# Ordering a graph's edges by source: an in-lane sort sent in groups of four, instead of placed single records

## The chip, the cores and the metric

The kernel runs on one core of a Trainium2 chip. The metric is the device time of one execution in microseconds (us). Engines: TensorE (PE, with its weight load PEld), VectorE (DVE), ScalarE (ACT), GpSimd (POOL) and SyncE (SP). SP and POOL issue DMAs: SP from descriptors made in hardware, POOL (the indirect ones) in software.

## The reference

Four graph layers run one after another over 6250 nodes of 128 features, all on the same 106250 edges (`src`, `dst`; `dst` comes sorted, `src` doesn't):

```python
edge_index = jnp.stack([src, dst])
h = jnp.maximum(_layernorm(x, axis=-1), 0.0)
x = x + _L0_gnn_ref(h, edge_index, ...)      # attention; softmax and sum over equal src
h = jnp.maximum(_layernorm(x, axis=-1), 0.0)
x = x + _L1_gnn_ref(edge_index, h, 6250, ...) # attention; softmax and sum over equal dst
h = jnp.maximum(_layernorm(x, axis=-1), 0.0)
x = x + _L2_gnn_ref(h, edge_index, ...)       # three rounds of sum over dst, then a dense update
h = jnp.maximum(_layernorm(x, axis=-1), 0.0)
x = x + _L3_gnn_ref(h, edge_index, edge_attr_128, ...)  # gated messages with edge features, sum over dst
```

Only the first layer sums by source:

```python
e = leaky(s_src[src] + s_dst[dst]);  v = exp(e - segment_max(e, src)[src])
v = v / segment_sum(v, src)[src];    out = segment_sum(v[:, None] * h[dst], src)
```

## The kernel before, in words

Nodes lie in 49 blocks of 128 (`BLKS`; block = number >> 7, place in it = number & 127). The layers work on tiles of 128 edges of which all have their summing node in one block; four tiles (`U`) make a batch. So edges must first be brought into order of blocks: by source for the first attention (`by_src`), by destination for all else (`by_dst`).

The front part does that. The edges lie in 128 lanes of 832 (`COLS`). `place_edges` (L239) runs once per order, all steps in a chain on VectorE (`link`: each waits for the one before it): it loads both ends from HBM, makes block and place in the block, counts the edges of each of 50 buckets in each lane (L345), sums the counts over lanes by small TensorE products, writes down which tile belongs to which block and packs that into words (L402 to L421), and then runs `place_pair` over 25 pairs of buckets (L423): a mask (L430), a running count (scan, L434) and a predicated copy (L439), all over 832 elements. The result is a slot for every edge.

`scatter` (L509) on GpSimd then sends each edge as a record of 4 words to its slot in a table in HBM. One indirect DMA (L531) carries one record per lane, 128 x 16 B; 832 of them carry all. Every eight sends, two copies stage records and slots (L522, L524). 672 sends stand in the destination block beside its VectorE work, and 32, 64 and 64 beside the weight loads, the norm and the dense product (`BESIDE`, L58). Each `nc.Block()` ends when all engines are through with it, so a block waits for its sends.

Destinations that come sorted need no scatter: a check (`in_order`, L354, L548) counts places where the block number falls. If there is none, `load_source_order` (L552) gathers the destination tiles as rows of the list itself (L577), and the table of the sources is loaded back as it was sent (L568). In the other case the destinations are scattered too.

Then the first attention (`attention`, L921) goes over 220 batches. GpSimd's `feed` (L880) issues four gathers per batch (L901), one per tile, into a ring of ten batches. `norm` (L704) and `dense` (L746) run between the layers; the second attention, three `spread` stages (L1107) and `gated` (L1163) go over the destination tiles.

Of the kernel before, what the change touches and what calls it, by code (L numbers as in the profile page):

```python
# [27 lines left out]
P = 128  # L28
# [22 lines left out]
REC = 4  # L51

# [5 lines left out]
BESIDE = (COLS // SU - 20, 4, 8, 8)  # L58
# [60 lines left out]
def gnn(nc, io, out):  # L119
    with ExitStack() as ctx:  # L120
# [26 lines left out]
        def blocks(slab, width=D, n=NB):  # L147
# [15 lines left out]
        by_src = {"idx": sb("src_idx", [P, TILES], I32), "lo": sb("src_lo", [P, TILES]),  # L163
                  "words": sb("src_words", [1, BATCHES], I32), "same": sb("src_same", [P, TILES])}
        by_dst = {"idx": sb("dst_idx", [P, TILES], I32), "lo": sb("dst_lo", [P, TILES]),
# [6 lines left out]
        sorted_dst = dram("sorted_dst", [P, PITCH * REC])  # L172
        pairs = dram("pairs", [ROWS + 1, 2 * P], I32)
# [65 lines left out]
        def place_edges(tag, key_in, nbr_in, home, table, order, with_loops, scatter_of=None):  # L239
# [11 lines left out]
            with ExitStack() as local, nc.Block() as block:  # L251
# [5 lines left out]
                @block.sync  # L257
                def _(sp):
                    sp.wait_ge(ready, 1)
                    for dst, src in ((v["key"], key_in), (v["nbr"], nbr_in)):  # L260
                        sp.dma_start(dst[0:P - 1, :], src[0:(P - 1) * COLS].rearrange("(p c) -> p c", c=COLS)
                                     ).then_inc(loaded, 16)
                        sp.dma_start(dst[P - 1:P, 0:LASTROW],
                                     src[(P - 1) * COLS:E].rearrange("(p c) -> p c", p=1)).then_inc(loaded, 16)
                    if with_loops:

                        sp.dma_start(last_i[1:P, :], key_in[0:(P - 1) * COLS].rearrange("(p c) -> p c", c=COLS)
                                     [:, COLS - 1:COLS], allow_slow_non_contiguous=True).then_inc(loaded, 16)


                        whole = (ROWS - 1) * P
                        for half, ends in ((0, key_in), (P, nbr_in)):
                            sp.dma_start(pairs[0:ROWS - 1, half:half + P],
                                         ends[0:whole].rearrange("(r c) -> r c", c=P)).then_inc(listed, 16)
                        sp.dma_start(pairs[ROWS - 1:ROWS, ONCE:P], key_in[whole:E].rearrange("(p c) -> p c", p=1)
                                     ).then_inc(listed, 16)
                        sp.dma_start(pairs[ROWS - 1:ROWS, 0:ONCE], nowhere[:, 0:ONCE]).then_inc(listed, 16)
                        sp.dma_start(pairs[ROWS - 1:ROWS, P:2 * P], nbr_in[E - P:E].rearrange("(p c) -> p c", p=1)
                                     ).then_inc(listed, 16)
                        sp.dma_start(pairs[ROWS:ROWS + 1, 0:P], nowhere).then_inc(listed, 16)  # L280
                        sp.dma_start(pairs[ROWS:ROWS + 1, P:2 * P], nbr_in[0:P].rearrange("(p c) -> p c", p=1)
                                     ).then_inc(listed, 16)
                        sp.wait_ge(listed, 7 * 16)
                        sp.wait_ge(ready, 3)
                        sp.dma_start(x_v[:, 0:BLKS - 1, :],
                                     io["x"][0:(BLKS - 1) * P, :].rearrange("(b p) f -> p b f", p=P)
                                     ).then_inc(listed, 16)
                        sp.dma_start(x_v[0:TAIL, BLKS - 1, :], io["x"][(BLKS - 1) * P:N, :]).then_inc(listed, 16)
                        sp.wait_ge(listed, 9 * 16)
                    sp.wait_ge(ready, 2)  # L290
                    sp.dma_start(table[:, 0:TILES * REC], fill).then_inc(cleared, 16)
                    sp.wait_ge(cleared, 16)

                @block.vector
                def _(dve):
                    count = [0]

                    def link(ins):

                        count[0] += 1  # L300
                        ins.then_inc(chain, 1)
                        dve.wait_ge(chain, count[0])

                    if with_loops:
                        dve.memset(last_i, 0)
                        dve.memset(nowhere, PADKEY)
                    dve.memset(v["key"], PADKEY)
                    dve.memset(v["nbr"], PADKEY).then_inc(ready, 1)

                    f = fill.rearrange("p (t w) -> p t w", w=REC)  # L310
                    link(dve.memset(f, 0.0))
                    dve.memset(f[:, :, 1:3], -1.0).then_inc(ready, 1)
                    if with_loops:
                        dve.memset(slab_x[:], 0.0).then_inc(ready, 1)
                    dve.wait_ge(loaded, 80 if with_loops else 64)
                    rec = v["record"]
                    link(dve.tensor_single_scalar(v["int"], v["key"], 7, ALU.logical_shift_right))
                    link(dve.tensor_copy(v["blk"], v["int"]))
# [1223 lines left out]
```

## Time and profile before

| | us |
|---|---|
| median of 3 runs | 8930.59 (8924.7 to 8936.52) |
| the profiled execution | 8947.19 |
| its span | 8945.1 |
| first attention's first index copy on GpSimd | 1535.79 |
| first attention, to the next stage's first instruction | 1536 to 2675 |

Busy over the span: TensorE 4552.5 us (51%), VectorE 4756.4 (53%), ScalarE 2411.8 (27%), GpSimd 6174.4 (69%). The span cut in 40 slices of 224 us (a digit is the busy share in tenths):

```profile
PE   0000002777775777744444444444444445899997
DVE  7860011666666667674333343434444344788887
ACT  0000001444443444430000010000100002799997
POOL 0487776777764777736777757777577773688886
```

Slices 0 to 6 are the front part, then come the first attention (to slice 11), the second (to 17), the three spreads (to 33) and the gated layer.

### The profile page before, as it was taken

How to read it: one execution, taken by the hardware profiler on the slowest of the kernel's cores; microseconds unless marked ns; L12 is line 12 of the kernel's file. 1: busy time of each engine (PE TensorE's matmuls, PEld its weight loads, DVE VectorE, ACT ScalarE, POOL GpSimd, SP SyncE). 2: the span in 40 equal slices, each digit the busy share in tenths (PEclk: the TensorE clock that was granted, in tenths of full speed). 3: DMA queues.
4: the chain of work that ended last, by engine and by line, in shares of the span. 5: the costliest groups of instructions: out<-in, count | busy, mean ns of one | idle time of the engine just before them, and what ended most of it. 6: DMA issues, size and time to landing. Idle time of an engine off the chain costs nothing. (4 is left out here: it accounts for less than half of the span.)

```text
span 8945.1 us, 142566 instructions
## 1 busy us (share of the span) xinstructions
PE 4552.5 (51%) x30116; PEld 4145.0 (46%) x30117; DVE 4756.4 (53%) x17155; ACT 2411.8 (27%) x5186; POOL 6174.4 (69%) x6677
## 2 busy tenths in 40 slices
PE   0000002777775777744444444444444445899997
PEld 0000001777765777743333343333433334788887
DVE  7860011666666667674333343434444344788887
ACT  0000001444443444430000010000100002799997
POOL 0487776777764777736777757777577773688886
PEclk9999997999998999975555555555555556999999
DMA  0100001222222222212111121212211111344444
GB/s 12 31 1 2 2 10 35 54 54 53 54 47 49 53 53 53 53 23 60 52 52 52 53 56 52 52 52 52 56 52 52 52 52 52 114 138 138 138 138 123
DMA packets 394960, 509.92 MB, mean 57 GB/s; under 512 B 129159, under 2 KB 293464, under 8 KB 394296
## 3 DMA queue, kind: packets, MB, share of 16 engines
q0 software_dynamic: 210000, 409.42, 18.0%
q1 hardware_dynamic: 184680, 98.02, 3.7%
q14 instruction: 257, 2.11, 0.1%
q8 instruction: 23, 0.38, 0.0%
HBM read 474.45 MB, written 33.38 MB: 57 GB/s over the span
## 5 line engine op out<-in xcount | busy, mean ns | idle before, releaser
L901 POOL DMA_INDIRECT rings<-tab,stage_idx x4400 | 4215.6, 958 | 1329.2 <-issue 1293.2
L1157 PE MATMUL r_o<-rings 128*128 128x128 f32 x5280 | 1366.0, 440 | 1971.5 <-DMA rings<-tab,stage_idx 1846.0
L1157 PEld LDWEIGHTS r_o<-rings 128*128 128x128 f32 x5280 | 1175.5, 328 | 2161.8 <-DVE slab_acc L1144 2040.7
L1135 DVE TENSOR_SCALAR rings<-lane,dst_noloop 128x128 f32<-128x128 f32 x2640 | 775.9, 295 | 1790.0 <-PE r_o L1157 1789.6
L873 POOL DMA_INDIRECT rings<-tab,stage_idx x880 | 923.3, 1049 | 237.8 <-issue 194.7
L531 POOL DMA_INDIRECT sorted_src<-scatter_rec,scatter_slot x832 | 862.9, 1037 | 240.5 <-issue 224.7
L772 ACT ACTIVATE rings<-slab_acc 128x256 f32 (+1 forms) x78 | 31.9, 409 | 3350.1 <-PEq L1113 3350.1
L1144 DVE TENSOR_TENSOR slab_acc<-slab_acc,r_o 128x128 f32 x2640 | 756.9, 287 | 203.8 <-PE r_o L1157 17.1
L1049 PE MATMUL a_x<-quarter,rings 128*128 128x128 f32 x3520 | 818.5, 316 | 0.0
L992 DVE SCALAR_TENSOR_TENSOR slab_acc<-slab_acc,slab_b,a_o 128x129 f32 x1760 | 609.4, 346 | 326.5 <-PE a_o L1069 231.2
L1051 PE MATMUL a_x<-own,quarter 128*128 x3520 | 719.2, 288 | 0.0
L1048 PE MATMUL a_x<-far_bf,slab_b 128*128 128x128 bf16 x1760 | 397.7, 226 | 563.5 <-issue 330.0
L1083 ACT ACTIVATE slab_b<-a_x 128x512 f32<-128x512 f32 x440 | 262.8, 597 | 1319.6 <-PE a_x L1051 1265.5
L1049 PEld LDWEIGHTS a_x<-quarter,rings 128*128 128x128 f32 x3520 | 566.2, 202 | 24.1
L1051 PEld LDWEIGHTS a_x<-own,quarter 128*128 128x128 f32 x3520 | 569.2, 203 | 0.1
L1092 ACT ACTIVATE slab_b<-slab_b 128x128 f32<-128x128 f32 x1760 | 557.2, 390 | 7.8 <-DVE slab_b L1026 6.8
L1298 PE MATMUL g_z<-w_edge,slab_h 128*128 128x256 f32 x1760 | 526.3, 381 | 0.0
L1069 PE MATMUL a_o<-rings,slab_b 128*128 128x129 f32 x3520 | 472.7, 278 | 0.3 <-DVE slab_acc L992 0.3
L1048 PEld LDWEIGHTS a_x<-far_bf,slab_b 128*128 128x128 bf16 x1760 | 180.7, 103 | 630.1 <-issue 524.4
L675 PE MATMUL w_ps<-slab_b 128*128 128x2 f32 x2 | 0.6, 364 | 875.4 <-DMA b_td<-in_bs 875.4
L1069 PEld LDWEIGHTS a_o<-rings,slab_b 128*128 128x128 f32 x3520 | 437.2, 195 | 0.5 <-ACT slab_b L1102 0.5
L1011 DVE CUSTOM_DVE_ANT_0 slab_b<-a_x,slab_b 128x128 f32<-128x128 f32 x1760 | 403.8, 285 | 18.2 <-ACT slab_b L1083 18.1
(310 smaller groups left out, 8752.0 us busy)
## 6 DMA issues: line engine op xcount, KB each, us to landing
rings<-tab,stage_idx POOLq DMA_INDIRECT x5280, 2.5
rings<-in_edge SPq DMA_DIRECT2D x880, 64.0 KB
sorted_src<-scatter_rec,scatter_slot POOLq DMA_INDIRECT x832, 2.1
tab<-slab_a SPq DMA_DIRECT2D x78, 128.0 KB, 1.8
tab<-rings SPq DMA_DIRECT2D x52, 131.0 KB, 2.3
tab<-rings SPq DMA_DIRECT2D x26, 256.0 KB, 2.2
out<-slab_x SPq DMA_DIRECT2D x1, 3072.0 KB
sorted_src<-rings SPq DMA_DIRECT2D x1, 1760.0 KB, 15.8
```

The lines of the kernel that those rows point to most:

```text
L531: pool.indirect_dma_start(out=target, out_offset=bass.IndirectOffsetOnAxis(ap=scatter_slot[:, before, k:k + 1], axis=0), in_=scatter_rec[: ...
L873: pool.indirect_dma_start(out=place[:, before, k, :], out_offset=None, in_=table, in_offset=bass.IndirectOffsetOnAxis(ap=stage[:, before, ...
L901: pool.indirect_dma_start(out=place[:, r, k, :], out_offset=None, in_=table, in_offset=bass.IndirectOffsetOnAxis(ap=stage_idx[:, half * AR ...
L992: dve.scalar_tensor_tensor(acc, acc, decay[(rr - 4) % 5][:, k:k + 1], op[r][:, k, 0:D + 1], ALU.mult, ALU.add).then_inc(merged, 1)
L1048: pe.matmul(xp[r][:, k, :], mask[r][:, k, :], far_bf[:], start=True, stop=False)
L1049: pe.matmul(xp[r][:, k, :], ring[:, rr, k, D + 1:D + 2].to_broadcast([P, P]), quarter[:], start=False, stop=False)
L1051: last = pe.matmul(xp[r][:, k, :], quarter[:], own[:, bass.ds(block_of[k], 1)].to_broadcast([P, P]), start=False, stop=True)
L1069: last = pe.matmul(op[c][:, k, 0:D + 1], prob_t[c][:, k, :], ring[:, (rr - 3) % ARING, k, 0:D + 1], start=True, stop=True)
L1092: act.activation(prob[c][:, k, :], score[c][:, k, :], ACT.Exp, bias=minus[c][:, k:k + 1], scale=1.0 - SLOPE)
L1135: last = dve.tensor_scalar(hot[r][:, k, :], lane[:], by_dst["noloop"][:, bass.ds(s * U + k, 1)], None, ALU.is_equal)
L1144: dve.tensor_tensor(acc, acc, op[r][:, k, :], ALU.add).then_inc(merged, 1)
L1157: last = pe.matmul(op[r][:, k, :], hot[r][:, k, :], ring[:, rr, k, :], start=True, stop=True)
```

## The change

The source order is made by a new function, `sort_sources`, ahead of the destination block. Each edge becomes one word: block << 21, destination << 8, place in the block, and a bit that makes it a normal float. Each lane then sorts its words on VectorE, eight at a time, by the maximum of eight and the replacement of those eight by zero. So that each block's edges in a lane fill whole groups of four, up to three empty words per block and lane are added: 980 words per lane (`KEYS`), 245 groups (`GROUPS`). One indirect DMA now sends one group of four words per lane, 128 x 16 B, to a table `grouped`, straight from the sorted lane with no staging copy. Half of the block counts are made on ScalarE from sums of signs, which also counts the destinations.

```diff
+GROUP = 4
+GROUPS = -(-(COLS + (GROUP - 1) * BLKS) // GROUP)
+KEYS = GROUPS * GROUP
+PER_TILE = P // GROUP
+TILES0 = 960
+BATCHES0 = TILES0 // U
+CHUNK0 = 8
-BESIDE = (COLS // SU - 20, 4, 8, 8)
...
+        def lanes_of(sp, lanes, edges, loaded):
+            for a, b in ((0, 112), (112, P - 1)):
+                sp.dma_start(lanes[a:b, :], edges[a * COLS:b * COLS].rearrange("(p c) -> p c", c=COLS)
+                             ).then_inc(loaded, 16)
...
+        def send_groups(pool, placed, passed, chunks):
+            for c in chunks:
+                if placed is not None:
+                    pool.wait_ge(placed, c + 1)
+                    hold_wait(pool, passed)
+                for j in range(c * 2 * CHUNK0, min(GROUPS, (c + 1) * 2 * CHUNK0)):
+                    pool.indirect_dma_start(
+                        out=grouped, out_offset=bass.IndirectOffsetOnAxis(ap=slot0[:, j:j + 1], axis=0),
+                        in_=ranked[:, j * GROUP:(j + 1) * GROUP].bitcast(I32), in_offset=None).then_inc(sent0, 16)
+        CHUNKS0 = -(-GROUPS // (2 * CHUNK0))
...
+                    link(dve.tensor_single_scalar(word, src_i, 7, ALU.logical_shift_right))
+                    link(dve.tensor_copy(src_blk, word))
+                    link(dve.tensor_single_scalar(word, word, 21, ALU.logical_shift_left))
...
+                    for b in range(HALF):
...
+                        dve.tensor_scalar(spot, src_blk, float(b), 0.0, ALU.is_equal, ALU.add,
+                                          accum_out=cnt0[:, b:b + 1]).then_inc(masked, 1)
...
+                    for c in range(CHUNKS0):
+                        n = min(2 * CHUNK0, GROUPS - c * 2 * CHUNK0)
...
+                        link(dve.tensor_tensor(h, group_no[:, js].unsqueeze(2).to_broadcast([P, n, BUCKETS]),
+                                               over(bound), ALU.is_ge))
+                        link(dve.tensor_tensor(h, h, over(jump), ALU.mult))
+                        link(dve.tensor_reduce(slot_f[:, 0:n], h, AX.X, ALU.add))
+                        link(dve.tensor_tensor(slot0[:, js], slot_f[:, 0:n], group_no[:, js], ALU.add))
+                        for i in range(c * CHUNK0, min((c + 1) * CHUNK0, -(-GROUPS // 2))):
+                            top = ranked[:, i * 8:(i + 1) * 8]
+                            hold_wait(dve, dve_passed)
+                            link(dve.max(top, keys))
+                            hold_wait(dve, dve_passed)
+                            link(dve.match_replace(keys, top, keys, 0.0))
+                        dve.sem_inc(placed, 1)
```

`hold_wait` is an increment that stands between a wait and the instruction behind it. The padding makes the source order longer: 960 tiles in 240 batches (`order["count"]`), where there were 880 in 220; `feed` and the four engines' loops of `attention` go by that count.

`place_edges` for the destinations keeps the numbers of tiles and rows; its counts come from ScalarE's sums, its place loop stands under a branch, and the last chunk of sends is put on its GpSimd program. `place_edges` for the sources, and both scatters, run only if the destinations aren't sorted or the padded order needs more than 960 tiles. Weights, norm and dense have no sends beside them:

```diff
-        place_edges("ps", io["src"], io["dst"], slab_acc, sorted_src, by_src, False)
-        place_edges("pd", io["dst"], io["src"], slab_a, sorted_dst, by_dst, True,
-                    scatter_of=("ss0", slab_acc, sorted_src, 0, BESIDE[0]))
-        load_weights(scatter_part(1))
-        norm("n0", scatter_part(2))
...
+        early = CHUNKS0 - 1
+        sort_sources(range(early))
+        place_edges("pd", io["dst"], io["src"], slab_a, by_dst, True, pool_program=rest_of_groups)
+        place_edges("ps", io["src"], io["dst"], slab_acc, fallback_src, False)
+        scatter_unordered()
+        load_weights()
+        norm("n0")
+        dense("d0", [h_v], [weights["l0"]], biases["l0"], W_ATT, table=tab0, own_column=D + 2)
+        load_orders()
```

`load_orders` takes the place of the two loading blocks: it loads `grouped` as 960 rows of 128 words, cuts off the block, turns the rows into columns on TensorE and splits destination and place, beside the gathers of the destination rows. The source order's tables move into `slab_a`, and `gated` gets three spare tiles in their stead.

## Rows read from the trace of the kernel before

**Rows 1.** The page's costliest groups: line, engine, operation, count, busy, mean ns, idle before.
```profile
L901 POOL DMA_INDIRECT rings<-tab,stage_idx x4400 | 4215.6, 958 | 1329.2 <-issue 1293.2
L531 POOL DMA_INDIRECT sorted_src<-scatter_rec,scatter_slot x832 | 862.9, 1037 | 240.5 <-issue 224.7
```

**Rows 2.** Busy by stretch (start:end, length, PE, PEld, DVE, ACT, POOL, clock, DMA share, GB/s).
```profile
605.00:1272.00 667.00, 0.00 (x0) 0.00 (x0) 0.00 (x0) 0.00 (x0) 511.61 (x634) 1.00 0.03 2
```

**Rows 3.** GpSimd in order of time (start, length), sends eight apart.
```profile
1232.75 0.98 POOL L531 DMA_INDIRECT sorted_src<-scatter_rec,scatter_slot  x1 [0.17 <-POOL scatter_slot L524]
...
1243.09 0.98 POOL L531 DMA_INDIRECT sorted_src<-scatter_rec,scatter_slot  x1 [0.16 <-POOL scatter_slot L524]
```

**Rows 4.** In order of time: weight stage on VectorE, then the second layer's norm and dense.
```profile
1272.70 0.17 DVE L687 MEMSET b_l<- 128x131 f32 x1 [668.28 <-PEq L251]
...
1298.70 0.28 DVE L699 TENSOR_TENSOR b_u<-w_ps,b_u 128x128 f32<-128x128 f32 x1
...
2690.41 7.08 DVE L723 TENSOR_REDUCE stats<-slab_x 128x52 f32<-128x6656 f32 x1 [1.13 <-PEq L137]
...
2721.06 0.72 ACT L772 ACTIVATE rings<-slab_h 128x256 f32<-128x256 f32 x2 [8.21 <-PEq L711]
...
2764.47 0.21 POOL L887 COPY stage_idx<-dst_idx 128x40 int32<-128x40 int32 x1 [107.47 <-SPq L948]
```

**Rows 5.** In order of time: the orders are loaded and the first attention begins.
```profile
1511.17 0.35 SPq L568 DMA_DIRECT2D slab_b<-sorted_src  x1
...
1519.59 0.94 DVE L596 CAST src_idx<-slab_b 128x880 int32<-128x880 f32 x1 [56.27 <-DMA slab_b<-sorted_src]
...
1532.57 1.07 DVE L610 SCALAR_TENSOR_TENSOR dst_noloop<-slab_h,dst_lo 128x880 f32<-128x880 f32 x1
...
1535.79 0.22 POOL L887 COPY stage_idx<-src_idx 128x40 int32<-128x40 int32 x1 [13.57 <-SPq L948]
```

**Rows 6.** VectorE in order of time: the first steps of the source placing.
```profile
15.81 1.52 DVE L312 MEMSET rings<- 128x1760 f32 x1 [0.43 <-DVE rings L311]
46.72 0.59 DVE L317 TENSOR_SCALAR slab_b<-slab_b 128x832 int32<-128x832 int32 x1 [29.38 <-DMA slab_b<-in_dst]
47.34 0.59 DVE L318 CAST slab_b<-slab_b 128x832 f32<-128x832 int32 x1
```

**Rows 7.** Instruction groups by form, 0 to 1400 us: count, busy us, mean ns, idle before.
```profile
L434 DVE TENSOR_TENSOR_SCAN slab_b<-slab_b,base 128x832 f32<-128x832 f32 x100 | 189.2, 1932 | 0.0
L439 DVE COPY_PREDICATED slab_b<-slab_b 128x832 f32<-128x832 int32 x100 | 106.7, 1067 | 7.3
L345 DVE TENSOR_SCALAR_CACHE_REDUCE slab_b<-slab_b,lane 128x832 f32<-128x832 f32 x100 | 100.2, 1074 | 0.1
L740 ACT ACTIVATE slab_b<-slab_h 128x3328 f32<-128x3328 f32 x2 | 6.0, 2976 | 10.4 <-DVE slab_h L726 10.4
L325 DVE TENSOR_TENSOR slab_b<-slab_b 128x832 f32<-128x832 int32 x1 | 1.0, 1025 | 0.0
L340 DVE TENSOR_REDUCE bucket<-slab_b 128x1 f32<-128x832 f32 x1 | 1.0, 1021 | 0.0
```

**Rows 8.** VectorE in order of time: from the destination counts to the last word.
```profile
397.65 0.15 DVE L350 COPY cnt<-ones 128x1 f32<-128x1 f32 x1
...
403.18 0.75 DVE L384 TENSOR_SCALAR slab_h<-slab_h,bucket 50x896 f32<-50x896 f32 x1
...
424.57 0.54 DVE L420 TENSOR_TENSOR dst_words<-dst_words,rings 1x220 int32<-1x220 int32 x1
```

**Rows 9.** In order of time: VectorE behind a wait that an increment follows.
```profile
1547.96 0.60 ACT L1083 ACTIVATE slab_b<-a_x 128x512 f32<-128x512 f32 x1 [89.29 <-PE a_x L1051]
...
1548.75 0.29 DVE L1011 CUSTOM_DVE_ANT_0 slab_b<-a_x,slab_b 128x128 f32<-128x128 f32 x1 [4.93 <-ACT slab_b L1083]
```

**Rows 10.** GpSimd in order of time, sends eight apart, beside VectorE's place loop.
```profile
501.87 1.72 POOL L531 DMA_INDIRECT sorted_src<-scatter_rec,scatter_slot  x1 [0.16 <-POOL scatter_slot L524]
...
515.97 1.72 POOL L531 DMA_INDIRECT sorted_src<-scatter_rec,scatter_slot  x1 [0.16 <-POOL scatter_slot L524]
```

More of the change, by code:

```diff
@@ new lines, in unordered, with _, body @@
+                def unordered(eng, body):
+                    with eng.If(is_in_order(eng) == 0):
+                        body(eng)
+                if not with_loops:
+                    @block.sync
+                    def _(sp):
+                        def body(sp):
+                            sp.wait_ge(ready, 1)
+                            lanes_of(sp, v["key"], key_in, loaded)
+                            lanes_of(sp, v["nbr"], nbr_in, loaded)
+                            sp.wait_ge(ready, 2)
+                            for table in (sorted_src, sorted_dst):
+                                sp.dma_start(table[:, 0:TILES * REC], fill).then_inc(cleared, 16)
+                            sp.wait_ge(cleared, 32)
+                        unordered(sp, body)
@@ L310, in _ @@
[L310 to L318, printed above, removed]
@@ L878, in gathers, with feed @@
             steps(pool, BATCHES, ring, 1, step, head=2)
-        def feed(pool, tag, table, idx, place, got, freed):
+        def feed(pool, tag, table, order, place, got, freed):
+            idx = order["idx"]
             staged, passed = sem(f"{tag}_staged"), sem(f"{tag}_passed")
@@ L947, in attention @@
             K = 4
+            count = order["count"]
             with ExitStack() as local, nc.Block() as block:
@@ L955, in _ @@
                 def _(pool):
-                    feed(pool, tag, table, order["idx"], ring, got, mixed)
+                    feed(pool, tag, table, order, ring, got, mixed)
                 @block.vector
@@ L993, in merge @@
                                                      op[r][:, k, 0:D + 1], ALU.mult, ALU.add).then_inc(merged, 1)
-                        if not (past(s, 1) and within(s, BATCHES + 1)):
+                        if not (past(s, 1) and within(s, count + 1)):
                             for k in range(U):
@@ L1030, in step @@
                         link(dve.tensor_tensor(drop[c], drop[c], run[now][:, 1:U + 1], ALU.subtract), 4)
-                    steps(dve, BATCHES, ARING, 4, step, load)
+                    steps(dve, count, ARING, 4, step, load)
                 @block.tensor
@@ L1054, in step @@
                             last.then_inc(scored, 1)
-                        if past(s, 2) and within(s, BATCHES + 2):
+                        if past(s, 2) and within(s, count + 2):
                             q = s - 2
@@ L1071, in step @@
                             last.then_inc(mixed, 1)
-                    steps(pe, BATCHES, ARING, 3, step, load)
+                    steps(pe, count, ARING, 3, step, load)
                 @block.scalar
@@ L1078, in step @@
                         r = rr % 2
-                        if within(s, BATCHES):
+                        if within(s, count):
                             act.wait_ge(scored, s + 1)
@@ L1083, in step @@
                             act.activation(score[r], xp[r][:], ACT.Relu, scale=4.0).then_inc(positive, 1)
-                        if past(s, 1) and within(s, BATCHES + 1):
+                        if past(s, 1) and within(s, count + 1):
                             q, c = s - 1, 1 - r
@@ L1102, in step @@
                             act.activation(prob_t[r], tp[:], ACT.Copy).then_inc(copied, 1)
-                    steps(act, BATCHES, ARING, 2, step)
+                    steps(act, count, ARING, 2, step)
         def spread(tag, table, sums):
```

724 lines of the change are left out of this document (478 added, 246 removed).

## The prediction

> **What bounds the kernel now.** I read the table by slices first, then the cost groups, then the busy time by stretch, then the order in time of the front part. In the page's slices the first seven show little TensorE work, while GpSimd is busy from the second on: a front part in which nothing of the four layers has begun. The cost groups name it [rows 1]: 832 scatter DMAs at L531, 862.9 us busy plus 240.5 us idle ahead of them, 1103 us of GpSimd's sequence. In the stretch from 605 to 1272 us GpSimd alone works; the four other engines' busy time is 0.00 [rows 2]. Eight sends take 10.34 us with their two staging copies [rows 3]. VectorE then begins the weight stage after 668.28 us idle [rows 4]. So the front part is bound by the count of scatter sends: place source edges (to about 297 us), place destination edges and send (to 1272), the last 160 sends dealt out beside weights, norm and dense, and the first attention feeds its gathers from 1535.79 us [rows 5]. All else follows in blocks that I expect to shift as a whole. The sum is therefore the new time of that first feed, plus what the 20 added batches cost.
>
> **The change part by part.** All times from the span's start.
>
> *Loading and building keys.* The constants and two memsets stay: the loads are issued at about 12 us. Before, the first use of them was at 46.72, after a wait of 29 us [rows 6]. The loads are now cut into 112, 15 and 1 rows. Another load, four times as large as one of these but over all partitions, was issued at 1511.17 and used at 1519.59 [rows 5]: 8.4 us. Six issues and such a wait give about 23 us; the ends are 19 and 47. Eleven steps over 832 elements: eight with one input at 0.63 us from start to start [rows 6], three with two inputs at 1.03 + 0.03 [rows 7]: 8.2 us, to 31. Counting: VectorE 25 blocks at 1.0 us (1.074 less the overlap with the next) [rows 7] = 25, to 56. ScalarE counts the other 25 beside it; 3328 elements take it 2.976 us [rows 7], so 832 stay under 1 us, and it starts some 6 us earlier: hidden, and 5 to 10 us late if its accumulator costs as much again. Its 49 destination counts run under the sort. Then 26 small steps and three trips to TensorE. From 397.65 to 403.18 twenty-one such steps with three trips took 5.5 us [rows 8]; 26, with a memset's gap, make 7 to 8: the sort begins at 64.
>
> *The sort.* KEYS is 980, so 123 rounds of a maximum of eight and a replacement, each over 980 elements. No row shows either operation. The nearest in form, a one-input reduction, takes 1.021 us for 832 elements [rows 7], one element per cycle of 1.04 ns plus 0.15; for 980 that is 1.175. The scan takes 1.932 [rows 7], two cycles per element; for 980 that is 2.24. I take 1.175, because both read one stream as the reduction does, and keep 2.24 as the other end. Each waits for the one before it. A plain chained step starts 0.03 us after the last one's end (46.72 + 0.59 to 47.34), a memset behind such a wait 0.43 [rows 6]; behind the same held wait as here, an increment in front of it, VectorE started 0.19 after its releaser (1547.96 + 0.60 to 1548.75) [rows 9]. I take 0.25, near the last. One round: 2 x (1.175 + 0.25) = 2.85 us. Ahead of every eight rounds stand four steps over 16 x 50 = 800 elements for the slots: two with two inputs and one reduction at about 1.0, one of 16 elements at 0.2: 3.3. A chunk is 8 x 2.85 + 3.3 = 26.1; fifteen make 392, and the last (three rounds, smaller slot steps) 10: 402, to 466. What follows (tile numbers, equalities, words) is what the code before did in the same way; one TensorE trip of two to four matmuls and ten steps, 11: to 477. This is the largest term and the largest uncertainty.
>
> The Trainium skill, page "VectorE: DVE Perf Modes", section "Two Vector instructions with no wait between them", counts the replacement as two instructions, a load of the eight values and then the replacement. The trace of before has no such pair. At the price of a smallest VectorE step, 0.15 to 0.2 us, 123 loads would add about 20 us, and the sum by that page is 8159 instead of 8139.
>
> *The sends.* GROUPS is 245, so 245 sends take the place of 832. A send without staging copies, as in the gathers, costs (4215.6 + 1329.2) / 4400 = 1.26 us [rows 1]: 16 sends 20.2 us. A chunk of sorting is 26.1, so GpSimd waits for VectorE and not the reverse; the sends of chunk 15 run beside the tail, and the last five stand in the destination block, behind three small operations: under 17 us with the landing, beside VectorE's 33. They are hidden; if a chunk of sorting takes less than 20.2, GpSimd becomes the bound and the front part ends at most 245 x 1.26 = 309 after the first chunk, which sets the low end.
>
> *Destination block.* Its counts (50 us) and place loop are gone. The descent check costs 3.5. From the end of counts to the last word was 397.65 to 425.1, 27.5 us [rows 8], and stays. A branch past the place loop, about 2: 33, to 510.
>
> *Skipped blocks.* Two blocks now hold only a branch for this input (sorted destinations; I counted 928 tiles against the 960 that fit). Such a block took 2.15 us before (1532.57 + 1.07 to 1535.79) [rows 5]; these bodies are longer, 3.5 each: to 517. The other end is 10 each.
>
> *Stages freed of sends.* Weights: VectorE from 1272.70 to 1298.98 [rows 4], 26.4 with 0.5 to hand over: to 544. The norm without sends beside it was 2690.41 to 2721.06, the dense stage 2721.06 to 2764.47 [rows 4]: 30.7 and 43.4, to 618. Loading the orders was 1511.17 to 1535.79 [rows 5], 24.6; one block (2.15) falls out and about 1 is added for the unpacking, of which most lies beside the indirect loads: 23.5, to 642. Both queues that the loads are moved past, SP's (edge lists, node features) and GpSimd's, hold nothing else by then: the edge lists and features are issued right behind the key loads and have 400 us.
>
> So the first attention starts at 642 instead of 1536: 894 us less.
>
> *Added batches.* It now has 240 batches, not 220. GpSimd's gathers are issued back to back there: 80 more at 1.26 [rows 1] make 101 us on the path. Padding tiles cost as much as others. The buffers moved to other places in SBUF and the three spare tiles cost nothing that a row shows.
>
> **The sum.** The profiled execution took 8947.2, its span 8945.1. 8947.2 - 894 + 101 = 8154. The median of the runs shown is 8930.59, 16.6 less; I carry that difference over: 8931 - 793 = 8138, rounded with its parts to 8139.
>
> **The rivals.**
>
> *Two cycles per element.* Maximum and replacement run like the scan. For: the scan shows that VectorE has such operations. Against: the scan needs its own last result, these do not read one back. Price: 123 x 2 x (2.24 - 1.175) = 262 us, time 8401; 8270 if one of the two does. The page "Vector Engine (DVE) Microarchitecture Reference" of the Trainium skill, section 3.9, describes the maximum as eight cells in series through which the stream passes, which would keep one element per cycle; no run here shows it yet.
>
> *VectorE holds up the sends.* Beside scans and predicated copies eight sends took 14.1 us (501.87 to 515.97) [rows 10] against 10.34 [rows 3], 1.73 a send without the copies. If the sort does the same, 16 sends take 27.7, over the 26.1 of a chunk, and GpSimd becomes the bound: 16 x 1.6 and the longer tail, about 30 us, 8169. Against: the scan reads two inputs, the sort one.
>
> *Slower: the sort eats the gain.* The whole gain of 793 stands against 123 rounds, 6.4 us a round; from 9.3 us a round the kernel is slower. If the maximum compared its eight values one after another, 980 elements x 8 cycles would be 8.2 us in place of 1.0, 123 x 7.1 = 877 more: 9016. Against: no operation of the trace shows more than two cycles per element.
>
> *The change doesn't do what it says.* If the check for fitting failed, both placings and 1664 sends would run one after another behind the sort: 477 + 33 + 10 + 176 + 287 + 2 x 104 x 10.34 = 3134 ahead of the weights, against 1273 with sends hidden after it, over 10,700 in all. The count of 928 tiles speaks against it.
>
> **How the numbers follow.** Forecast as worked out 0.78; two cycles in one or both operations 0.13; held-up sends 0.05; slower by the maximum 0.03; fallback 0.01. The likeliest gives 8139. Low end: a round at the GpSimd pace (about 2.1 us, 8 x 2.1 + 3.3 = 20.2) takes off 90: 8050. High end: both operations at two cycles, 8400. 0.2% of 8931 is 18 us, about what measurements of this kernel can tell from no change; only a price of 775 to 811 us would end within it. Faster 0.95, same 0.01, slower 0.04.
>
> **What would show it right or wrong.** In the changed profile: 123 maxima and 123 replacements with a mean near 1.18 us; a round near 2.85; no sends after about 500; the first attention's first gather near 642; 960 gathers there, 80 x 1.26 us longer; all later stages with their old lengths. It is wrong if the rounds take over 4 us, if GpSimd's idle time between chunks is gone, or if an attention stage changes its pace per batch.

## The result, and the profile after

The changed kernel takes 8119.26 us (median of 4 runs, 8111.84 to 8121.78) against 8931.07 for the kernel before (4 runs, 8924.7 to 8936.52) beside it: a ratio of 0.909, 95% interval 0.9074 to 0.9106. The forecast was 8139, between 8050 and 8400. The profiled execution took 8111.84 us, its span 8110.1. In two batches together nine runs of the changed kernel have a median of 8116.61 and lie between 8106 and 8127. Differences below are against that 8116.61 where no other run is named, and a few microseconds of a single difference mean nothing.

The cost groups of the front part (0 to 640 us; count, busy us, mean ns, idle before) answer to the 832 sends of [rows 1] and to the forms of [rows 7]:

```profile
L273 POOL DMA_INDIRECT grouped<-slab_acc x245 | 238.1, 972 | 209.1 <-DVEq L455 133.8 <-issue 75.3
L452 DVE MAX8 slab_acc<-slab_acc 128x8 f32<-128x980 f32 x123 | 145.4, 1182 | 18.2 <-DVE slab_acc L454 0.5
L454 DVE MATCH_REPLACE8 slab_acc<-slab_acc 128x980 f32<-128x980 f32 x123 | 143.2, 1164 | 0.3 <-issue 0.3
L446 DVE TENSOR_TENSOR slab_a<-slab_a 128x800 f32<-128x800 f32 x15 | 14.9, 993 | 0.5
L454 DVE MATCH_VALUE_LOAD slab_acc<-slab_acc 128x8 f32 x123 | 11.3, 92 | 18.3 <-DVE slab_acc L452 0.5
```

There are 245 sends in place of 832, and GpSimd waits 133.8 us for VectorE. 65 of them lie ahead of the first send, until the first chunk is sorted; behind it GpSimd waits about 5 us ahead of each chunk:

```profile
83.02 1.33 POOL L273 DMA_INDIRECT grouped<-slab_acc  x1 [64.99 <-DVEq L455]
...
108.32 1.12 POOL L273 DMA_INDIRECT grouped<-slab_acc  x1 [5.03 <-DVEq L455]
```

The bound of the front part has moved from GpSimd to VectorE, and the sends lie only some 5 us a chunk below it. The busy time by stretch says the same, and is to be held against the 667 us of [rows 2] in which GpSimd alone worked: in the 400 us of the sort VectorE is busy for 354.

```profile
57.00:457.00 400.00, 3.56 (x4) 1.16 (x4) 353.83 (x447) 34.40 (x72) 231.56 (x239) 1.00 0.02 1
```

VectorE in order of time, from the first use of the loads (29.38 us of waiting in [rows 6], 2.07 here) through the first round of the sort and the second chunk's beginning:

```profile
17.91 0.59 DVE L378 TENSOR_SCALAR slab_b<-slab_b 128x832 int32<-128x832 int32 x1 [2.07 <-DMA slab_b<-in_dst]
...
57.07 0.99 DVE L444 TENSOR_TENSOR slab_a<-slab_a 128x800 f32<-128x800 f32 x1
...
60.46 1.18 DVE L452 MAX8 slab_acc<-slab_acc 128x8 f32<-128x980 f32 x1
61.78 0.09 DVE L454 MATCH_VALUE_LOAD slab_acc<-slab_acc 128x8 f32 x1
61.86 1.16 DVE L454 MATCH_REPLACE8 slab_acc<-slab_acc 128x980 f32<-128x980 f32 x1
63.17 1.18 DVE L452 MAX8 slab_acc<-slab_acc 128x8 f32<-128x980 f32 x1
...
82.19 0.99 DVE L444 TENSOR_TENSOR slab_a<-slab_a 128x800 f32<-128x800 f32 x1
```

A round is 63.17 - 60.46 = 2.71 us: the maximum, 0.14 idle, the load of the eight values, the replacement, 0.15 idle. A chunk is 82.19 - 57.07 = 25.1. Then the end of the sort's stage, both engines in order of time:

```profile
458.10 0.96 POOL L273 DMA_INDIRECT grouped<-slab_acc  x1 [0.31 <-issue]
461.09 0.14 POOL L767 IOTA row_of<- 128x8 f32 x1 [2.02 <-ACTq L525]
461.11 1.02 DVE L570 TENSOR_TENSOR slab_b<-slab_b 128x831 f32<-128x831 f32 x1 [5.42 <-PEq L311]
...
497.22 0.17 DVE L988 MEMSET b_l<- 128x131 f32 x1 [5.76 <-PEq L837]
...
521.54 0.16 DVE L995 COPY w_l<-w_ps 128x2 f32<-128x2 f32 x1 [24.03 <-PE w_ps L982]
...
523.32 7.08 DVE L1024 TENSOR_REDUCE stats<-slab_x 128x52 f32<-128x6656 f32 x1 [0.30 <-PEq L947]
...
620.21 0.22 POOL L1189 COPY stage_idx<-slab_a 128x40 int32<-128x40 int32 x1 [12.71 <-SPq L1251]
...
1860.85 0.20 DVE L1704 TENSOR_SCALAR node<-slab_acc 128x49 f32<-128x49 f32 x1 [0.33 <-PEq L1251]
```

VectorE was done at 455.7 and waits 5.42 us for GpSimd's last sends of this stage (458.10 + 0.96). The weight stage begins at 497.22 where it began at 1272.70 [rows 4], and the first attention feeds its gathers from 620.21 instead of 1535.79 [rows 5]: 915.6 us earlier. It ends where VectorE begins the next stage, at 1860.85, so it lasts 1240.6 us, 101.5 more than before, where it ended at 2674.86:

```profile
2674.86 0.20 DVE L1402 TENSOR_SCALAR node<-slab_acc 128x49 f32<-128x49 f32 x1 [0.33 <-PEq L948]
```

Together that is -814, against -812 by the medians. The two profiled executions are 835 us apart; the other 21 lie behind the first attention. A second profile of the changed kernel has 617.03 in place of 620.21, so 3 us at that instant mean nothing either.

### The profile page after: what moved, and what is told of

Its sections match the earlier page's. It is cut to its first block and busy times, and to the rows that moved or that the text cites. A ratio compares the mean times of both kernels' runs of the same rounds, so it can differ in the third digit from the quotient of the medians.

```text
span 8110.1 us, 143697 instructions
## 1 busy us (share of the span) xinstructions
PE 4627.7 (57%) x30762; PEld 4212.9 (52%) x30763; DVE 4735.1 (58%) x17499; ACT 2530.6 (31%) x5474; POOL 5560.2 (69%) x5967
## 3 DMA queue, kind: packets, MB, share of 16 engines
q0 software_dynamic: 193776, 413.55, 20.2%
## 5 line engine op out<-in xcount | busy, mean ns | idle before, releaser
L1352 PE MATMUL a_x<-quarter,rings 128*128 128x128 f32 x3680 | 855.6, 316 | 0.0
L1295 DVE SCALAR_TENSOR_TENSOR slab_acc<-slab_acc,slab_b,a_o 128x129 f32 x1840 | 637.4, 346 | 334.2 <-PE a_o L1372 245.1
L1354 PE MATMUL a_x<-own,quarter 128*128 x3680 | 751.1, 288 | 0.0
L1352 PEld LDWEIGHTS a_x<-quarter,rings 128*128 128x128 f32 x3680 | 592.5, 203 | 25.2
L1354 PEld LDWEIGHTS a_x<-own,quarter 128*128 128x128 f32 x3680 | 594.4, 203 | 0.2
L1395 ACT ACTIVATE slab_b<-slab_b 128x128 f32<-128x128 f32 x1840 | 582.7, 390 | 13.2 <-DVE slab_b L1329 11.3
L1372 PE MATMUL a_o<-rings,slab_b 128*128 128x129 f32 x3680 | 492.3, 277 | 0.0
L273 POOL DMA_INDIRECT grouped<-slab_acc x245 | 238.1, 972 | 209.1 <-DVEq L455 133.8
L1603 PEld LDWEIGHTS g_z<-slab_a,slab_h 128*128 128x128 f32 x1760 | 335.1, 190 | 45.5
```

The costliest lines, as they stand in the source:

```text
L1295: dve.scalar_tensor_tensor(acc, acc, decay[(rr - 4) % 5][:, k:k + 1], op[r][:, k, 0:D + 1], ALU.mult, ALU.add).then_inc(merged, 1)
L1352: pe.matmul(xp[r][:, k, :], ring[:, rr, k, D + 1:D + 2].to_broadcast([P, P]), quarter[:], start=False, stop=False)
L1354: last = pe.matmul(xp[r][:, k, :], quarter[:], own[:, bass.ds(block_of[k], 1)].to_broadcast([P, P]), start=False, stop=True)
L1372: last = pe.matmul(op[c][:, k, 0:D + 1], prob_t[c][:, k, :], ring[:, (rr - 3) % ARING, k, 0:D + 1], start=True, stop=True)
L1395: act.activation(prob[c][:, k, :], score[c][:, k, :], ACT.Exp, bias=minus[c][:, k:k + 1], scale=1.0 - SLOPE)
```

## The experiments

Each is an edit of the changed kernel, but for the first, which is one of the kernel before.

**Half of the sends, in the kernel before.**

```diff
-                    for k in range(SU):
+                    for k in range(0, SU, 2):
```

> The kernel before with every second one of its 832 sends of single records left out (416 stay; the records left out never reach the table, all later stages keep their sizes). Theory (in the kernel before the stretch from 469 to 1530 us lasts as long as its sends, 1.26 us each, whatever VectorE does beside them): 416 x 1.265 = -526 us, range -500 to -545. Rival A (the table's clearing, the copies of each eight records or the waits for landed sends set it, not the count): -260 us or less. Rival B (other work beside the sends, the placing by the other end, takes the place as the bound): the gain stops where that work ends, about 230 us after the first send, so still -526; only a run that left out more would show it.

Measured: 8400.49 (8395.61 to 8402.38), -531 against 8931.10. The first attention begins at 993.31 instead of 1535.79. That is 542 us for 416 sends, 1.30 each: the count of sends did bound that front part, and rival A falls. Where rival B's other work would take over is not shown.

**Half of the sends, in the changed kernel.**

```diff
-                for j in range(c * 2 * CHUNK0, min(GROUPS, (c + 1) * 2 * CHUNK0)):
+                for j in range(c * 2 * CHUNK0, min(GROUPS, (c + 1) * 2 * CHUNK0), 2):
```

> The changed kernel with 123 of its 245 sends of four records: only every other group is sent, the rest of the table keeps its filled value (what is computed is left out there, the later stages run over the same number of batches). Theory (VectorE's rounds of two instructions set the front, the sends lie beside them): the time changes by -5 to 0 us; the sort still ends near 455 us, the chunk period stays 25.4 us, GpSimd's waits for a chunk grow from 133.8 us by about 122 x 1.26 = 154 us to some 290 us. Up to 5 us may be gained where the last chunk's sends now end before VectorE's tail does (in the changed kernel they ended 3 to 5 us after it). Rival A (the sends' own pace on GpSimd still sets the front, as in the kernel before): 122 x 1.26 = -154 us. Rival B (the sends stretch VectorE's rounds by sharing its way to memory): the round of 2.72 us gets shorter in proportion to the sends left out; if half of what lies over the two busy times (2.72 - 1.18 - 1.16 - 0.09 = 0.29 us) goes, 123 x 0.15 = -18 us.

Measured: 8124.28 (8118.19 to 8127.82), +8, above the -5 to 0 of the theory. The sends' group (columns as above):

```profile
L273 POOL DMA_INDIRECT grouped<-slab_acc x123 | 120.4, 979 | 313.5 <-DVEq L455 278.0 <-issue 35.4
```

GpSimd's wait for VectorE grows from 133.8 to 278.0, as the theory says, and the front part gains 7.0 us (first attention at 613.21; 3.8 against the second profile), of which 4.9 is the wait at the stage's end (5.42 to 0.56). Neither rival's gain is there: maxima and replacements keep 1182 and 1164 ns. The first attention lost 17 us; the last experiment below shows where.

**No replacement.**

```diff
-                            hold_wait(dve, dve_passed)
-                            link(dve.match_replace(keys, top, keys, 0.0))
```

> The changed kernel without the instruction that takes the eight found keys out of the lane (every round then finds the same eight; the number of sends and all later batches stay). Theory (VectorE's rounds set the front, with GpSimd's sends as the next bound): a round falls from 2.72 to about 1.33 us, a chunk from 25.4 to about 14 us, which is less than its 16 sends take (16 x 1.26 = 20.2 us): so GpSimd becomes the bound, the last send ends near 57 + 14 + 245 x 1.263 = 380 us instead of 459, and the time falls by 70 to 90 us. Rival A (VectorE alone, no floor by the sends): 123 x 1.39 = -171 us. Rival B (the sends or something else sets the front already): 0 to -10 us.

Measured: 8042.81 (8036.23 to 8047.24), -74; the first attention begins at 542.08, 78.1 us earlier. Not the 171 that VectorE saved. VectorE's first instruction of the destination block:

```profile
385.13 1.02 DVE L568 TENSOR_TENSOR slab_b<-slab_b 128x831 f32<-128x831 f32 x1 [100.47 <-PEq L311]
```

It has waited 100.47 us for the end of a stage in which GpSimd is now the bound. The prediction's floor (16 sends to a chunk, 20.2 us) is real and lies 74 to 78 us below the changed kernel; the low end of 8050 was set by it.

**Two maxima.**

```diff
+                            link(dve.max(top, keys))
+                            hold_wait(dve, dve_passed)
```

> The changed kernel with the search for the eight greatest issued twice in each round (the second finds the same eight, so nothing else changes). Theory (VectorE's rounds set the front one for one): 123 x 1.33 us (1.18 busy and the wait for itself) = +163 us, range +155 to +172. Rival (the front has slack to GpSimd's sends or to what follows): less than that by the slack; with the sends as the bound, GpSimd waits 133.8 us in the changed kernel, so +163 - 134 = about +30 us.

Measured: 8290.02 (8287.3 to 8294.07), +173, a microsecond over the range. The first attention begins 157.2 us later (777.36): 123 x 1.33 = 163.6, less the 4.2 by which VectorE's wait at the stage's end gets shorter (1.26 in place of 5.42), and 2 of scatter. The rest is the first attention, 17 us longer again. VectorE's rounds are the bound, with no slack.

**220 batches.**

```diff
-                  "count": BATCHES0}
+                  "count": BATCHES}
```

> The changed kernel with its first attention cut from 240 to the 220 batches that the kernel before ran (the last 20 batches of the order by source, with the edges in them, are left out). Theory (each batch of the first attention costs its full period, 1240.6 us / 240 = 5.17 us): 20 x 5.1 = -101 us, range -95 to -107. Rival (the added batches are empty ones that cost less, or lie beside something else, and what the first attention lost comes from elsewhere, slower gathers from a table in groups of four for instance): -20 us or less, with the rest still lost over 220 batches.

Measured: 8000.22 (7998.3 to 8000.74), -116, more than the -95 to -107 of the theory; the first attention is 113.6 us shorter. By the medians that is 13 more than twenty periods, and 1127.0 us for 220 batches is 12 less than the kernel before needs for 220. So the 101.5 us are not simply 20 batches. By the index copies of the turns (10 batches each) a turn takes 50.2 us here, 50.7 before (that saves 10 over the 21 turns up to the last copy), and from the last index copy to the end the changed kernel takes 85.7 us, the run of 220 batches 72.0, the kernel before 74.1. In that last turn the DMA share rises (rows in the next experiment). By the reference's edges 928 of the 960 tiles hold groups, so the last 8 batches are empty, and their places name row 0.

**Empty places that name many rows, and one other row.**

```diff
-                    dve.memset(fill, 255).then_inc(ready, 1)
+                    dve.tensor_scalar(fill.rearrange("p (a b) -> p a b", b=104),
+                                      lane[:, 0:104].unsqueeze(1).to_broadcast([P, MOST0 // 104, 104]),
+                                      256.0, 255.0, ALU.mult, ALU.add).then_inc(ready, 1)
```

(For the second run the factors are 0.0 and 25855.0: row 100 for all.)

> The changed kernel with the empty places of its table filled with words that name 104 different rows (lane number) instead of row 0 for all; the lane's mark that keeps an empty place out of the sums stays, so the result is the same. In the changed kernel the last turn of the first attention, with the 32 empty tiles, shows a DMA share of 0.63 (0.23 before it) and ends 85.7 us after its index copy, against 74.1 us in the kernel before and 71.4 us in the run of 220 batches. Theory (128 lanes that all gather one row queue up at it): that stretch shrinks by 10 to 14 us, its DMA share falls under 0.3, the time falls by 10 to 14 us. Rival (the slow gathers come from something else, for the kernel before also gathers row 0 in its 26 empty tiles and shows 0.23 there): 0 +/- 5 us, the share stays above 0.6.

> The changed kernel with its empty places naming row 100 for all instead of row 0. Theory A (any single row that all 128 lanes gather queues up): as the changed kernel, the last turn of the first attention 85 us with a DMA share over 0.6. Rival (row 0 alone is slow, or what was slow was not the single row): as with the spread fill, 72 us and a share of 0.2, -13 us.

Measured: many rows 8095.97 (8090.85 to 8102.64), -21; row 100 8112.12 (8108.6 to 8114.06), -4, which is no difference. The same stretch of the last turn in the changed kernel, with many rows, and with row 100 (columns as in [rows 2]: the share of the DMA engines is the last but one):

```profile
1782.00:1835.00 53.00, 37.28 (x277) 35.35 (x278) 27.66 (x153) 18.80 (x56) 38.19 (x39) 0.87 0.76 44
```
```profile
1782.00:1835.00 53.00, 40.96 (x344) 38.92 (x344) 33.45 (x187) 23.76 (x71) 37.17 (x39) 0.97 0.20 52
```
```profile
1782.00:1835.00 53.00, 39.34 (x278) 37.37 (x277) 26.78 (x147) 19.61 (x59) 36.09 (x38) 0.81 0.87 44
```

The rate is 44, 52 and 44 GB/s, the share 0.76, 0.20 and 0.87. The last turn takes 72.5 us with many rows (13 less), 86.0 with row 100; the medians' other 8 us lie in no stage of the profile, whose execution, at 8102.64, is the longest of the five. So in this kernel 128 lanes that gather one row, be it row 0 or row 100, keep the DMA engines busy four to five times as long for the same bytes (in the stretch from 1235 to 1735 us of the changed kernel, with real tiles, the share is 0.23). What stays open: by its code the kernel before too fills its empty tiles (26 by the reference's edges) with row 0, and its last gathers, from 2630 to 2660 us, show a share of 0.21 to 0.27. So one row alone doesn't make gathers slow, and what else it takes is not shown.

**One load in place of two.**

```diff
-            for a, b in ((0, 112), (112, P - 1)):
+            for a, b in ((0, P - 1),):
```

> The changed kernel with each of its two lane loads in one transfer of 127 rows instead of 112 and 15 rows (the same bytes, one transfer fewer each). Theory (a load of 127 rows lands as slowly as the loads of the kernel before, 46.7 us against the 17.9 us at which VectorE goes on in the changed kernel, and nothing covers the wait): +25 to +30 us. Rival (VectorE has other work until then, or the rows' number has nothing to do with it): -2 to +3 us.

Measured: 8141.85 (8139.76 to 8143.42), +25.

```profile
47.03 0.59 DVE L378 TENSOR_SCALAR slab_b<-slab_b 128x832 int32<-128x832 int32 x1 [31.16 <-DMA slab_b<-in_dst]
```

The first use is at 47.03, as in the kernel before (46.72, [rows 6]): the cut of the load into 112, 15 and 1 rows is worth 29 us on the path, of which the profile shows 26.8 at the first attention. Why the load in one transfer is so slow is told by the DMA share (the last but one column, as in [rows 2]), here with 127 rows and in the changed kernel with 112 and 15, there beside the first transfers of what follows:

```profile
18.00:25.00 7.00, 0.00 (x0) 0.00 (x0) 0.00 (x0) 0.00 (x0) 0.07 (x1) 1.00 0.06 26
```
```profile
14.00:16.00 2.00, 0.00 (x0) 0.00 (x0) 1.84 (x1) 0.00 (x0) 2.00 (x4) 1.00 0.89 203
```

0.06 is one sixteenth: the 127 rows keep the equivalent of one of the 16 DMA engines busy, at 26 GB/s, and the cut load nearly all of them, at 203. The kernel before shows 0.06 and 26 from 20 to 25 us as well.

**Weights loaded during the sort.**

```diff
                    sp.dma_start(x_v[0:TAIL, BLKS - 1, :], io["x"][(BLKS - 1) * P:N, :]).then_inc(listed, 16)
+                    for w_dst, w_src in loads:
+                        sp.dma_start(w_dst, w_src).then_inc(got, 16)
```

> The changed kernel with the weights' 32 loads issued during the sort (staged in another place), so that the stage after the sort only computes with them. In the changed kernel that stage lasts 26.1 us, nearly all of it a wait for the loads. Theory (the wait stands alone on the path): -20 to -24 us; the loads slow the sort by nothing that can be seen, as they land in the first 100 us beside VectorE's rounds. Rival A (they delay the lane loads, the table's fill or the features behind them, or the sends): the gain is given back, -10 to 0 us. Rival B (the norm after it waits for something else that ends at the same time): 0.

Measured: 8090.74 (8088.68 to 8093.84), -26. The weight stage lasts 503.65 - 497.71 = 5.9 us instead of 26.1, the sort starts and ends where it did; the first attention begins 21.2 us earlier. The loads were a bare wait; the medians' other 5 us are no more than the scatter of the runs.

**The three together, then the slots beside the sort.** The three edits are the early weights, the spread fill and `early = CHUNKS0 - 2`. For the slots:

```diff
+                        act.activation(side[b % 4], group_no[:, 0:GROUPS], ACT.Sign, bias=first[:, b:b + 1]
+                                       ).then_inc(drawn, 1)
+                        act.activation(diag[b % 4], ident[:], ACT.Copy, scale=jump[:, b:b + 1]).then_inc(drawn, 1)
...
+                        pe.matmul(jumps[:, 0:GROUPS], diag[b % 4], side[b % 4], start=(b == 0),
+                                  stop=(b == BUCKETS - 1)).then_inc(summed0, 1)
...
+                            link(dve.tensor_scalar(slot_f[:, 0:GROUPS], jumps[:, 0:GROUPS], 0.5, half[:, 0:1],
+                                                   ALU.mult, ALU.add))
+                            link(dve.tensor_tensor(slot0, slot_f[:, 0:GROUPS], group_no[:, 0:GROUPS], ALU.add))
...
-                        link(dve.tensor_reduce(slot_f[:, 0:n], h, AX.X, ALU.add))
-                        link(dve.tensor_tensor(slot0[:, js], slot_f[:, 0:n], group_no[:, js], ALU.add))
```

`first` is 0.5 - bound for each of the 50 buckets, `half` half of the sum of the jumps: a sign of plus or minus one, halved, with half of the sum, counts a jump once where the group lies behind the bound. The two steps on VectorE stand behind the second chunk.

> The changed kernel unchanged, beside the runs of this batch, for the small differences: two earlier runs gave more than their profiles did (the weights loaded early -28.5 us by the medians, -20.2 by its stage in the profile; the spread fill -23.3 against -13.2). If the medians drift between batches by some 5 us, 8110 to 8125 us; if the medians of the first batch hold, 8116 to 8122.

> The changed kernel with three edits: the weights loaded during the sort, the empty places naming 104 rows, and the sends of the last two chunks (21) instead of the last one (5) left to the next stage, so that the sort's stage no longer ends with GpSimd (5.4 us that VectorE waits there). Theory (the three stand one behind another on the path and add up): by the profiles -20.2 - 13.2 - 5 = -38 us against the changed kernel, by the medians of the two earlier runs -57; -38 to -57. Rival (the 21 sends, 26.5 us, don't fit beside the next stage's 36 us, or the last of them hold up the stage after): some 5 to 15 us less.

> The same three edits, and the slots of all 245 groups computed once, on ScalarE and TensorE beside the first rounds (a sum over 50 buckets of a sign times a jump), instead of in 16 pieces of 3.4 us on VectorE. Theory (VectorE's chain sets the front one for one, the sends have 133.8 us of waits to lose): 16 x 3.4 = 54 us less than the run with three edits, less up to 5 us for the two steps that stay; -45 to -55 against it. Rival A (the sends become the bound once a chunk lasts 21.8 us, against the 20.2 us of its 16 sends and a start later by a chunk): -30 us or less against it. Rival B (ScalarE's 100 instructions take longer than the first two chunks, 43 us, and VectorE waits for them): the gain less that wait.

Measured: the changed kernel again 8115.29 (8105.6 to 8127.2); three edits 8075.88 (8072.29 to 8078.59), -41, the sum by the profiles (-38) and not by the medians of the two runs; with the slots beside the sort 8038.53 (8030.54 to 8042.55), another -37, short of the -45 to -55 of the theory. That last one computes what the kernel before does in 0.900 of its time (95% interval 0.8987 to 0.9012), 1% less than the changed kernel. The work of ScalarE and TensorE for the slots, and the sends, in the front part (columns as above):

```profile
L273 POOL DMA_INDIRECT grouped<-slab_acc x245 | 236.6, 966 | 160.6 <-DVEq L496 84.3 <-issue 76.3
L390 ACT ACTIVATE slab_h<-slab_a 128x245 f32<-128x245 f32 x50 | 24.3, 485 | 14.0 <-DVEq L481 14.0
L392 ACT ACTIVATE slab_h<-ident,slab_a 128x128 f32<-128x128 f32 x50 | 19.2, 385 | 0.0
L529 PE MATMUL s_jumps<-slab_h 128*128 128x245 f32 x100 | 34.1, 444 | 2.4 <-ACT slab_h L392 2.4
```

ScalarE's 100 instructions are busy for 43.5 us, but they overlap and take 34.2 from the first to the last (57.38 to 91.60); VectorE needs the sums at 100.87 and doesn't wait. GpSimd's 84.3 us of waiting now lie almost all ahead of its first send (83.7): behind that it sends without a wait for VectorE, and these sends end at 388.3, 17 us before VectorE's tail. So little more is to be had from a faster sort alone. The first attention begins at 546.28, 49.6 us earlier than with three edits: the theory holds there. But 16.7 us are lost in the first attention. Its gathers on GpSimd, with three edits and with the slots beside:

```profile
L1204 POOL DMA_INDIRECT rings<-tab,stage_idx x960 | 913.8, 952 | 289.8 <-issue 278.0 <-PE a_o L1373 9.9 <-POOL stage_idx L1190 2.0
```
```profile
L1220 POOL DMA_INDIRECT rings<-tab,stage_idx x960 | 930.5, 969 | 289.9 <-issue 276.8 <-PE a_o L1389 9.7 <-POOL stage_idx L1206 3.4
```

The busy times differ by 16.7 us, and that is the whole loss: gathers that take up to 1.5 us instead of 0.94. The granted clock of the stretch is 0.94 in both. One of the long gathers:

```profile
656.26 0.69 DVE L1298 TENSOR_TENSOR slab_b<-lane_bf,slab_a 128x512 bf16<-128x512 bf16 x1 [4.33 <-issue]
656.41 1.36 POOL L1220 DMA_INDIRECT rings<-tab,stage_idx  x1 [0.30 <-issue]
```

Between 700 and 1300 us 27 of 471 gathers took over 1.15 us, and each of them overlapped this comparison on VectorE. Of the others 27% overlapped it too, and the trace tells the two apart: what counts is which began first. The 57 gathers that began inside a comparison took longer the more of it was left (1.45 us with over 0.6 left, 1.27 with 0.4 to 0.5, 0.94 with under 0.1); the 90 that were under way when a comparison began took 0.944 on average and none over 0.954.

Summed over the first attention, the time beyond 0.944 us of the gathers that began inside a comparison is 23.9 us here and 7.1 with three edits: that difference is the 16.7. It is 7 to 11 in all runs of the changed kernel with 50.2 to 50.4 us a turn (the changed kernel, one load, both fills, early weights, three edits, 220 batches), 15 without the replacement (50.5), 17.5 in the kernel before (50.7), and 24 to 25 with 50.8 to 51.0 (half the sends of either kernel, two maxima, slots beside). So the pace of the first attention follows how GpSimd's gathers fall on VectorE's comparison, and that is where half the sends and two maxima lost most of their 17 us. What sets that phase was not tried.

## Why the prediction was right

**The bound.** Right, and shown from both sides: 416 sends fewer took 531 us from the kernel before, 122 fewer took nothing from the rounds of the changed one.

**Loads and counts.** Forecast 23 for the first use and 64 for the sort's begin; measured 17.91 and 57.07. The wait was mis-sized by 5 us: it was taken from the load of the orders (8.4 from issue to use), and the lanes' six transfers, issued from 11.9 to 14.0, were used 3.9 after the last issue. The other 2 us lie in the counts and small steps. That the wait is short because of the cut, which the prediction assumed without a row for it, is shown by the run with one load.

**The sort.** Maximum 1.182 and replacement 1.164 us against 1.175: 1.21 and 1.19 ns an element, as the one-input reduction in [rows 7] with 1.23, and not the scan's 2.32. The wait for the one before was mis-sized: 0.25 taken, 0.145 measured, less than the nearest row's 0.19 [rows 9]. So the round is 2.71 and not 2.85, the loop 387.5 and not 402.

The Trainium skill's rule in "VectorE: DVE Perf Modes" (section "Two Vector instructions with no wait between them") is right that the replacement is two instructions: 123 loads of the eight values stand in the trace, 92 ns each. By the estimate beside it they would add 20 us; they add 0.08 to a round, 10 us in all, and the shorter waits gave back more.

**The sends.** Right that they lie beside the sort and that a chunk's 16 sends set a floor. Beside maxima and replacements a send takes 0.96 to 0.97 us and follows the one before by 1.26, not the 1.73 of [rows 10], so the rival of stretched sends falls. Wrong by 5 us that the last ones are hidden: "the sends of chunk 15 run beside the tail", 16 of them end 3.4 us after VectorE's tail (455.7), and the stage ends with them. Leaving 21 instead of 5 to the next block takes that away (0.56 in place of 5.42).

**Blocks behind the sort.** Tail 11.1 (forecast 11), destination block 30.3 (33), two skipped blocks 5.8 (7), weights 26.1 (27), norm to first gather 96.9 (98). All deviations together, -6.9 - 14.5 + 5.4 - 2.7 - 1.2 - 0.9 - 1.1, make the 21.8 us by which the first attention begins earlier than forecast (620.2, not 642).

**Added batches.** 101 forecast, 101.5 measured, by two errors of opposite sign: that this term came out is luck. "Padding tiles cost as much as others" is false: the last 8 batches cost 13 us more than with many rows. And the other turns took 50.2 us in place of 50.7, 10 us less over 21 turns. The prediction had named a changed pace per batch as a sign of being wrong; it changed by 1%, most of it by the gathers stretched beside the comparison (17.5 us before, 9.1 after).

**The rest of the difference.** The profile-based sum was 8154 and the profiled execution took 8112: 21.8 are the front part, the other 21 lie in the stages after the first attention, 6270 us in the profile of before and 6249 after. A second profile of the changed kernel has 6264 there, and the profiles of the changed kernel and its edits lie between 6247 and 6264: executions differ by that much. The forecast had carried over the 16.6 us by which the profiled execution of before lay above the median, which takes in most of the 21.

## What to carry to other kernels

When the work of a bound engine is cut by batching it (four records a send), work out at once which engine makes the batches: it is the next bound, and the old one's pace is the floor to which it pays to speed it up; both can be measured by leaving out half of one and one step of the other. When a load is waited for, look at its DMA share: 0.06 is one engine's worth of 16, and cutting the load into 112 and 15 rows took 29 us off. Filling the unused places of a gather list with different rows instead of one took 13 us off here. Look at what stands still between stages, too: three small edits there and one product moved to idle engines gave another 78 us.

## What the runs showed of the hardware

- A maximum of eight over 980 float32 elements takes 1.18 us, a replacement of eight 1.16 and its load of values 0.09; a chained step behind an increment starts 0.145 us after the one before.
- A load of 127 rows of 832 words was used 31 us after VectorE was ready for it, at a DMA share of 0.06; the same bytes as 112 and 15 rows after 2, at 0.89.
- In the changed kernel 128 lanes that gather one and the same row raise the DMA share from 0.20 to 0.76 or 0.87 while GpSimd issues them as before; the kernel before shows no such rise.
- A gather issued by GpSimd that begins while VectorE's two-input bfloat16 comparison runs takes up to 1.5 us instead of 0.94; one that began before the comparison keeps 0.94, and beside the maximum or the replacement a send takes 0.96 to 0.97. The Trainium skill, page "SBUF — State Buffer", section "SBUF: two separate sides", says that VectorE with two inputs in SBUF and a GpSimd instruction that reads SBUF share a pair of ports as a lock, which whichever starts first keeps for its whole instruction while the other waits. The gathers above agree; whether a comparison in turn waits for a gather was not looked at. The stretch costs 24 us of 1243 in the run with the slots beside the sort, 7 of 1226 with three edits.
